# Copying x into the PSUM tile of h, and splitting 14 product tiles instead of 11, in a CIN recommendation tower

**Profiler page.** One profiled execution on the slowest core, in us unless ns is written; L12 is line 12 of the kernel. 1 busy time (PEld: TensorE's weight loads), 2 busy tenths in 40 slices (PEclk: granted clock), 3 DMA queues, 4 the chain that ended last, 5 costly groups with the idle time before them and its releaser, 6 DMA issues.

```text
span 2106.1 us, 27096 instructions
## 1 busy us (share of the span) xinstructions
PE 2039.9 (97%) x6728; PEld 1264.4 (60%) x6728; DVE 1863.6 (88%) x906; ACT 1674.0 (79%) x3095; POOL 1536.4 (73%) x772
## 2 busy tenths in 40 slices
PE   1799999999999999999999999999999999999999
PEld 1456666666666656656666666666666666666654
DVE  2899999999999999999999999999999999999981
ACT  3788888788788788788788788788888888878862
POOL 3678778778778778778778778777777877877740
PEclk9899999999999999999999999999999999999999
DMA  8787787777777777777778778778778778778720
GB/s 188 156 177 155 160 174 155 165 166 162 162 163 165 163 161 166 161 159 168 164 153 174 161 152 176 163 153 174 159 156 175 155 163 171 155 162 168 159 51 0
DMA packets 120866, 330.19 MB, mean 157 GB/s; under 512 B 25617, under 2 KB 42161, under 8 KB 120850
## 3 DMA queue, kind: packets, MB, share of 16 engines
q1 hardware_dynamic: 111746, 320.01, 70.9%
q0 software_dynamic: 8192, 8.40, 2.0%
q10 hardware_dynamic: 912, 1.59, 0.2%
HBM read 313.12 MB, written 16.78 MB: 157 GB/s over the span
## 4 chain that ended last, share of the span: by engine, by line
PE 60%; POOL 17%; issue 14%; DVE 6%; ACT 1%; DMA 1%; DVEq 1%; POOLq 0%; SPq 0%; ACTq 0%
PE acc L470 58%; POOL low L259 16%; DVE low L402 4%; DVE squares_parts L407 2%; PE h_a L532 0%; PE h_b L532 0%; PE acc L532 0%; DMA shifts<-x_twice 0%; ACT h_b L568 0%; DVE cut L394 0%; ACT acc L585 0%; ACT high L551 0%; DMA base_sb<-in_table_base 0%; DVEq L204 0%; DVE whole L394 0%
## 5 line engine op out<-in xcount | busy, mean ns | idle before, releaser
L259 POOL TENSOR_TENSOR low<-cut,high 128x1024 fp32r<-128x1024 f32 x448 | 1058.9, 2400 | 401.0 <-DVE low L402 348.7
L470 PE MATMUL acc<-whole,w_sb 128*128 128x512 f32 x2048 | 920.2, 592 | 0.0
L551 ACT ACTIVATE high<-cut 128x2048 fp32r<-128x2048 f32 (+1 forms) x384 | 681.1, 1774 | 246.0 <-DVE cut L394 243.0
L470 PEld LDWEIGHTS acc<-whole,w_sb 128*128 128x128 f32 x2048 | 387.7, 189 | 413.5 <-issue 398.5
L470 PE MATMUL acc<-high,w_high 128*128 128x512 f32 x1408 | 548.4, 470 | 64.0 <-DVE low L402 38.3
L247 POOL DMA_INDIRECT gath<-in_tables,rows_sb x256 | 465.2, 1817 | 112.5 <-issue 62.4
L394 DVE TENSOR_TENSOR cut<-h_b,shifts 128x2048 f32<-128x2048 f32 x192 | 438.5, 2284 | 12.4 <-ACT h_b L568 12.4
L470 PE MATMUL acc<-high,w_low 128*128 128x512 f32 x1408 | 438.6, 393 | 0.0
L394 DVE TENSOR_TENSOR whole<-h_a,shifts 128x2048 f32<-128x2048 f32 x192 | 438.4, 2283 | 0.0
L470 PE MATMUL acc<-low,w_high 128*128 128x512 f32 x1408 | 435.7, 391 | 0.0
L402 DVE TENSOR_TENSOR low<-cut,high 128x2048 fp32r<-128x2048 f32 x128 | 293.4, 2292 | 139.7 <-ACT high L551 137.7
(11 more groups left out here) (37 smaller groups left out, 671.4 us busy)
## 6 DMA issues: line engine op xcount, KB each, us to landing
shifts<-x_twice SPq DMA_DIRECT2D x512, 256.0 KB, 5.9
shifts<-x_twice SPq DMA_DIRECT2D x256, 512.0 KB, 8.6
x<-x_twice SPq DMA_DIRECT2D x256, 128.0 KB, 2.6
x_twice<-gath SPq DMA_DIRECT2D x256, 64.0 KB, 1.6
gath<-in_tables,rows_sb POOLq DMA_INDIRECT x256, 8.6
w_sb<-in_w_whole ACTq DMA_DIRECT2D x1, 576.0 KB, 6.8
shifts<-in_wt SPq DMA_DIRECT2D x1, 512.0 KB, 3.4
whole<-in_w_cut ACTq DMA_DIRECT2D x1, 448.0 KB, 5.9
```

What stands on the lines that cost most here:

```text
L259: op = pool.tensor_tensor(low[r][:, e, :], made(c, unit)[:, e, :], high[r][:, e, :].bitcast(f32), ALU.subtract)
L470: last = pe.matmul(acc[:, cols], w, x[:, cols], start=start, stop=stop)
L551: act.activation(high[r][:, 0:n, :], made(c, unit)[:, 0:n, :], ACT.Copy).then_inc(high_made, 1)
```

**Starting point.**

| quantity | value |
|---|---|
| time, median of 3 | 2108.23 us (2107.5 to 2108.28) |
| the profiled execution's own time | 2107.96 us |
| its span | 2106.1 us |
| busy: TensorE, VectorE, ScalarE, GpSimd | 2039.9, 1863.6, 1674.0, 1536.4 us |
| granted TensorE clock, mean | 0.995 |
| GpSimd idle before its lows, for VectorE's low | 348.7 us, 62 times |
| VectorE product, 128x2048 (mean of one) | 2284 ns |
| VectorE low, 128x2048 | 2292 ns |
| GpSimd low, 128x1024 | 2400 ns |
| ScalarE high, 128x2048 and 128x1024 (500 to 1500 us) | 1917 and 1058 ns |
| ScalarE spread of h_b (32 partitions), of h_a (64) | 1073, 1079 ns |
| ScalarE sum of one sample: activation, and reading its accumulator | 273, 202 ns |
| issue to landing: gather, store, load of x | 8.6, 1.6, 2.6 us |

**Reference program.**

```python
e = jnp.stack([tbl_0[ids[:, 0]], ..., tbl_31[ids[:, 31]]], axis=1)    # (1024, 32, 64)
# layer i of two; x0 = e, h = e at first, then the first 64 rows of layer 0's output
z = jnp.einsum('bhd,bmd->bhmd', h, x0).reshape(batch, H * M, dim)
out = jax.nn.relu(jnp.einsum('bcd,oc->bod', z, Ws[i]) + bs[i][None, :, None])
...
z = jnp.sum(jnp.concatenate(finals, axis=1), axis=-1)                 # 64 + 128 numbers a sample
h = jnp.concatenate([z, dense_ctx], axis=1)
h = jnp.maximum(h @ W_top1 + b_top1, 0.0)
h = jnp.maximum(h @ W_top2 + b_top2, 0.0)
y = h @ W_top3
```

**Modification.** Three more tiles are split (14, where 11 were): GpSimd's lows go from 7 to 9 and VectorE's from 4 to 5 tiles a chunk. ScalarE copies x into h_b (`lift`) between the uses of h_b as h, and the products of layer 0 read h_b; so h_b is now spread last, and h_a takes the four small activations. The squares' whole value is written over x. The sums of layer 1 are reduced from PSUM (acc1) and no longer from a copy in SBUF. The back four shift tiles have one buffer where they had two, and are loaded one chunk later. The orders on ScalarE and VectorE change with it: the square's high part and 12 of the 16 sums of layer 0 stand ahead of the high of b2, and VectorE's lows stand together at the end of its step.

```diff
-POOL_LOWS = {("b", 0): 2, ("b", 1): 2, ("b", 2): 1, ("l0", 1): 2}
-DVE_LOWS = {("a", 2): 2, ("l0", 0): 2}
+POOL_LOWS = {("b", 0): 2, ("b", 1): 2, ("b", 2): 2, ("b", 3): 1, ("l0", 1): 2}
+DVE_LOWS = {("a", 2): 2, ("a", 3): 1, ("l0", 0): 2}
...
-SUMS_EARLY = 8
+BACK = SHIFTS - FRONT
+SUMS_EARLY = 12
 RING_WHOLE = 4
-RING_SPLIT = 3
+RING_CUT = 3
 PARTS = 3
+SINGLES = 2
...
-        shifts = [sb(f"shifts{p}", [128, SHIFTS, COLS]) for p in range(2)]
+        front = [sb(f"front{p}", [128, FRONT, COLS]) for p in range(2)]
+        back = sb("back", [128, BACK, COLS])
         whole = [sb(f"whole{r}", [128, PAIR, COLS]) for r in range(RING_WHOLE)]
-        cut = [sb(f"cut{r}", [128, PAIR, COLS]) for r in range(RING_SPLIT)]
+        cut = [sb(f"cut{r}", [128, PAIR, COLS]) for r in range(RING_CUT)]
         high = [sb(f"high{r}", [128, PAIR, COLS], f32r) for r in range(PARTS)]
         low = [sb(f"low{r}", [128, PAIR, COLS], f32r) for r in range(PARTS)]
-        relu1 = sb("relu1", [OUTS, COLS])
-        squares = relu1[0:FIELDS, :]
+        high_one = [sb(f"high_one{r}", [128, 1, COLS], f32r) for r in range(SINGLES)]
+        low_one = [sb(f"low_one{r}", [128, 1, COLS], f32r) for r in range(SINGLES)]
...
-            if unit in SPLIT:
-                return cut[place(split_units, RING_SPLIT, c, unit)[0]]
+            if SPLIT.get(unit) == PAIR:
+                return cut[place(cut_units, RING_CUT, c, unit)[0]]
             return whole[place(whole_units, RING_WHOLE, c, unit)[0]]
 
-        def part(c, unit):
-            return place(split_units, PARTS, c, unit)[0]
+        def parts(c, unit):
+            if SPLIT[unit] == PAIR:
+                r, last = place(cut_units, PARTS, c, unit)
+                return high[r], low[r], last
+            r, last = place(single_units, SINGLES, c, unit)
+            return high_one[r], low_one[r], last
+
+        def squares_of(c):
+            return whole[RING_WHOLE - 2][0:FIELDS, 0, :] if is_first(c) else x4[0:FIELDS, :]
...
                 low_part(c, ("b", 2))
+                low_part(c, ("b", 3))
                 if exists(after(ahead(c))):
                     gather(after(ahead(c)))
...
-                    sp.wait_ge(squares_made, number(c) + 2)
+                    sp.wait_ge(squares_low_made, number(c) + 2)
                     wait_stored(ahead(c))
-                    if is_zero(c):
-                        sp.wait_ge(unit_made, count(pairs, (0, 1), ("l0", 1)))
-                    else:
-                        sp.wait_ge(unit_made, count(pairs, c, ("a", 0)))
+                    sp.wait_ge(unit_made, count(pairs, c, ("a", 0)))
                     load_x4(ahead(c))
-                    load_shifts(ahead(c), 0, PAIR, front0_in)
+                    load_front(ahead(c), 0)
                     sp.wait_ge(unit_made, count(pairs, c, ("a", 1)))
-                    load_shifts(ahead(c), PAIR, FRONT, front1_in)
+                    load_front(ahead(c), 1)
+                if exists(after(c)):
                     sp.wait_ge(unit_made, count(pairs, c, ("a", 3)))
-                    load_shifts(ahead(c), FRONT, SHIFTS, back_in)
+                    load_back(after(c))
                 if exists(after(ahead(c))):
                     store(after(ahead(c)))
...
-                    dve.wait_ge(x4_in, number(c) * (16 * GROUPS) + 16 * GROUPS)
+                    if is_first(c):
+                        dve.wait_ge(x4_in, number(c) * (16 * GROUPS) + 16 * GROUPS)
+                    else:
+                        dve.wait_ge(lifted, number(c) - 1)
                     dve.wait_ge(front0_in[p], c[0] * (16 * GROUPS) + 16 * GROUPS)
...
-                x = x4 if kind == "l0" else h_a if kind == "a" else h_b
+                if kind == "l0":
+                    x = x4 if is_first(c) else h_b
+                else:
+                    x = h_a if kind == "a" else h_b
                 a = x[:, :].rearrange("p (a n) -> p a n", a=1).to_broadcast([128, PAIR, COLS])
-                b = shifts[p][:, j * PAIR:(j + 1) * PAIR, :]
+                if j * PAIR < FRONT:
+                    b = front[p][:, j * PAIR:(j + 1) * PAIR, :]
+                else:
+                    b = back[:, j * PAIR - FRONT:(j + 1) * PAIR - FRONT, :]
...
                 dve.wait_ge(squares_made, number(c) + 1)
-                dve.tensor_tensor(squares_parts[2 * FIELDS:, :], squares, squares_parts[0:FIELDS, :].bitcast(f32),
+                dve.tensor_tensor(squares_parts[2 * FIELDS:, :], squares_of(c), squares_parts[0:FIELDS, :].bitcast(f32),
                                   ALU.subtract).then_inc(squares_low_made, 1)
 
             def sums1(c):
-                dve.wait_ge(acc1_free, number(c) + 1)
+                dve.wait_ge(relu1_made, number(c) + 1)
                 dve.tensor_reduce(feats1[:, bass.ds(number(c) * CHUNK, CHUNK)],
-                                  relu1[:, :].rearrange("p (b d) -> p b d", d=DIM),
+                                  acc1[:, :].rearrange("p (b d) -> p b d", d=DIM),
                                   mybir.AxisListType.X, ALU.add).then_inc(summed1, 1)
...
                 product(c, ("b", 1))
-                product(c, ("a", 1))
                 if not is_zero(c):
                     sums1(before(c))
+                product(c, ("a", 1))
                 product(c, ("b", 2))
                 product(c, ("b", 3))
                 product(c, ("a", 2))
                 product(c, ("a", 3))
                 if exists(ahead(c)):
                     product(ahead(c), ("l0", 0))
+                    product(ahead(c), ("l0", 1))
                 low_part(c, ("a", 2))
-                if exists(ahead(c)):
-                    product(ahead(c), ("l0", 1))
+                low_part(c, ("a", 3))
+                if exists(ahead(c)):
                     low_squares(ahead(c))
                     low_part(ahead(c), ("l0", 0))
...
-            def square(c):
+                act.activation(h[:, 0:n, :], made(c, unit)[:, 0:n, :], ACT.Copy).then_inc(high_made, 1)
+
+            def square_high(c):
                 act.wait_ge(x4_in, number(c) * (16 * GROUPS) + 16 * GROUPS)
                 if not is_zero(c):
                     act.wait_ge(unit_used, count(order, c, "squares", 1))
-                x = x4[0:FIELDS, :]
-                act.activation(squares, x, ACT.Square)
-                act.activation(squares_parts[0:FIELDS, :], x, ACT.Square)
-                act.activation(squares_parts[FIELDS:2 * FIELDS, :], x, ACT.Square).then_inc(squares_made, 1)
+                act.activation(squares_parts[0:2 * FIELDS, :], x4[0:2 * FIELDS, :], ACT.Square)\
+                    .then_inc(squares_high_made, 1)
+
+            def square_whole(c):
+                if not is_first(c):
+                    act.wait_ge(squares_high_made, number(c) + 1)
+                    act.wait_ge(lifted, number(c) - 1)
+                act.activation(squares_of(c), x4[0:FIELDS, :], ACT.Square).then_inc(squares_made, 1)
+
+            def lift(c):
+                act.wait_ge(unit_made, count(pairs, c, ("b", 3), back=2))
+                act.activation(h_b[:, :], x4[:, :], ACT.Copy).then_inc(lifted, 1)
+
+            def spread_a(c):
+                act.wait_ge(unit_used, count(order, c, L0[-1]))
+                if not is_zero(c):
+                    act.wait_ge(unit_made, count(pairs, c, ("a", 3), back=1))
+                for g in range(GROUPS):
+                    lo = HID + (g + 1) % 2 * FIELDS
+                    last = act.activation(h_a[g * FIELDS:(g + 1) * FIELDS, :], acc0[lo:lo + FIELDS, :],
+                                          ACT.Relu, bias=b0_sb[lo:lo + FIELDS, 0:1])
+                last.then_inc(h_a_ready, 1)
 
             def spread_b(c):
                 act.wait_ge(unit_used, count(order, c, L0[-1]))
                 if not is_zero(c):
-                    act.wait_ge(unit_made, count(pairs, c, ("b", 3), back=1))
-                for g in range(GROUPS):
-                    lo = HID + (g + 1) % 2 * FIELDS
-                    last = act.activation(h_b[g * FIELDS:(g + 1) * FIELDS, :], acc0[lo:lo + FIELDS, :],
-                                          ACT.Relu, bias=b0_sb[lo:lo + FIELDS, 0:1])
+                    if exists(after(c)):
+                        act.wait_ge(unit_made, count(pairs, after(c), ("l0", 1)))
+                    else:
+                        act.wait_ge(unit_made, count(pairs, c, ("b", 3), back=1))
+                for lo in (0, HID):
+                    last = act.activation(h_b[lo:lo + HID, :], acc0[HID:OUTS, :],
+                                          ACT.Relu, bias=b0_sb[HID:OUTS, 0:1])
                 last.then_inc(h_b_ready, 1)
-
-            def spread_a(c):
-                if not is_zero(c):
-                    act.wait_ge(unit_made, count(pairs, c, ("a", 3), back=1))
-                for lo in (0, HID):
-                    last = act.activation(h_a[lo:lo + HID, :], acc0[HID:OUTS, :],
```

(123 more changed lines are left out.)

**Forecast.** A loop of one chunk, from gather through store, x, ScalarE and GpSimd's lows to the next gather, was taken as the bound: links sum to 31.8 us, 64 times 31.75 plus 99 is 2,131; predicted 2,130 us, range 2,070 to 2,190.

**Effect.** New time over old: 1.0275, so slower.

The changed kernel takes 2165.62 us (median of 4 runs, 2164.39 to 2166.75), the kernel before beside it 2108.26 us: a ratio of 1.0275, 95% interval 1.0263 to 1.0288, so it is slower by 2.7%. One chunk repeats after 32.3 us (store to store, the mean of six chunks between 907.34 and 1101.07 us), in the kernel before after 31.4 us (six chunks between 912.87 and 1101.09 us). Sixty-four times the difference of 0.92 us is 59 us, and the time grew by 57: the loss is in the steady chunks, not at the start or the end.

What follows compares the result with a forecast made beforehand.

Steps and rivals of the forecast that it cites:

- TensorE sets the pace before, and three more split tiles take about 1 us a chunk off it: TensorE's matmuls: one chunk repeats after 31.32 us before; three more split tiles leave TensorE about 30.0 us.
- one tile was reckoned at 0.36: TensorE's matmuls for one tile: six at about 1.36 us when split, four at about 1.72 us when whole.
- The late gather closes a loop over x, and that loop sets the period: Gather behind GpSimd's ninth low: store, load of x, squares, sums, high, lows and next gather form a loop of 31.8 us.
- The loop is 31.75 us long: Loop from gather to next gather: its links sum to 31.8 us; 64 times 31.75 plus 99 gives 2,131 us.
- end of the gather to the store: Last gather's end to the store: estimated at 3 us with the load of the back shifts finished, 6.1 before.
- four gathers: GpSimd's gathers beside VectorE's four lows: 7.7 us for the four; one start takes 2.88 beside a low, otherwise 0.96.
- The way to the other side: the gathers slip into VectorE's gaps in 6 us, and the loop falls under 30.5: Gathers in 6 us; ScalarE's row and GpSimd's four lows then set about 30.9 us, 2,077 in all; faster overall 0.36.

**Why the prediction was right in its direction, in part by luck, and too small in its size.**

The main cause: the change makes a loop of one chunk about 32.2 us long, longer than the 31.4 us at which the kernel ran before. The loop goes from the end of a gather through the store, the load of x, the square, 12 sums and the high of b2 on ScalarE, and the lows of b2 and b3 on GpSimd, to the next gather, which stands behind those lows. With the gather taken one chunk further ahead, and nothing else changed, the changed kernel takes 2088.3 us and not 2165.6: the dependence on the gather costs 77 us, more than the whole loss of 57. The kernel before had the same chain, but without the sums ahead of the high and with one low behind it, not three; it had slack, for its square waited for VectorE's sums (94.2 us in 61 waits) and not for x.

- *TensorE sets the pace before, and three more split tiles take about 1 us a chunk off it.* Only in part. With 12 split tiles, b3 and a3 left whole, a chunk takes 30.5 us and TensorE is 96% of the chain. But that is 0.9 us less than with the 11 tiles before, where one tile was reckoned at 0.36: by these figures TensorE's own work before comes to about 30.9 of the 31.4 us (an estimate), and TensorE was 60% of the chain. By that estimate the rest was waiting; its weight loads waited for GpSimd's lows, for one (48.4 us in 61 waits, 18.4 of them in one). The saving of all three tiles never reached the time in the changed kernel, in which TensorE waits 1.65 us for GpSimd's low ahead of b0.
- *The late gather closes a loop over x, and that loop sets the period.* Right. Three edits that touch different links each gave back 58 to 77 us: the gather earlier (2088.3 us), the square moved behind the sums and the high (2107.6), the indices added earlier (2094.4).
- *The loop is 31.75 us long.* Here the step failed, in the terms of the sum. The links, as predicted and as the trace of one chunk shows them:

| link | predicted, us | measured, us |
|---|---|---|
| end of the gather to the store | 3.0 | 1.7 |
| store, and load of x until the square starts | 7.4 | 7.6 |
| square | 1.1 | 1.0 |
| 12 sums | 3.6 | 3.5 |
| high of b2 | 1.9 | 2.0 |
| lows of b2 and b3 | 7.1 | 7.0 |
| addition of the indices, and the wait behind it | no term | 3.1 |
| four gathers | 7.7 | 6.3 |
| sum | 31.8 | 32.2 |

  The term that was missing is the addition of the indices, which GpSimd makes ahead of the gathers. I had seen that a gather beside a VectorE low lasts 2.88 us and not 0.96, but not that this addition would be held in the same way: 2.28 us for 128x4 integers, 0.19 before, and 0.78 more until the first gather starts. The two other large errors run the other way: the 7.7 us are what two gathers held by a low and two free ones add up to, and the four took 6.3 from the first start to the last end; and the store, put at 3.0 us behind the last gather as an estimate that no row of before showed, came after 1.7. The measured period, 32.3 us on average, is 0.55 us above the predicted 31.75, and 64 times that is the 35 us between 2,131 and 2,166.

  That the sum came out so near, and on the right side, was luck: two terms that were 2.7 us too long stood in for one of 3.1 that was not there. With those two as measured, and still nothing for the addition, the sum is 29.1 us, below the 31.4 of before, and the forecast would have been a faster kernel. With the addition moved to the start of GpSimd's step, the changed kernel takes 2094.4 us and a chunk 31.1, less than before. So the loss against the kernel before hangs on the very link that the sum left out.

- *The way to the other side: the gathers slip into VectorE's gaps in 6 us, and the loop falls under 30.5.* The gathers nearly did, in 6.3 us, but the addition ahead of them kept the loop at 32.2. With b3 and a3 left whole, the addition and the gathers together took 6.6 us, now that they began beside a product that reads h_b from PSUM, and the kernel ran at 2066.4 us.

The Trainium skill, "SBUF — State Buffer", section "Who interferes with whom", states that a VectorE instruction with two SBUF inputs contends with a GpSimd instruction that reads SBUF, and that the order of issue decides which of two such instructions is blocked. The trace agrees for the addition of the indices: it starts 0.05 us behind VectorE's low and ends 0.05 us behind it; with the square moved behind the sums and the high, it starts 0.03 us ahead of that low and takes 0.19 us.

What stays open is what sets the 30.7 us a chunk once the gather is taken a chunk further ahead: GpSimd's own work (lows, addition and gathers, about 30.5 us together) or the row of highs and spreads on ScalarE. No run separates them.

**What to carry to other kernels.**

When an engine off the critical path is given more work, look for what it starts behind that work: here two more GpSimd lows stood in front of a gather whose data came back, through a store, a load and another engine's list, as the wait of those same lows. Sum such a loop link by link and divide by the chunks it spans; if the sum exceeds the period, start the transfer a chunk earlier, which gave back 77 us here. Give every instruction in the loop a term, however small it looks: the one of 0.19 us that had none took 2.28. Ask too whether the last of the added work pays: with 12 tiles split and not 14 the changed kernel ran at 2066.4 us, faster than with the gather moved. And place small GpSimd work that starts a transfer beside VectorE instructions with an operand in PSUM: the addition took 0.20 and 0.21 us there.

**What the runs showed of the hardware that was not expected.**

An addition of 128x4 integers on GpSimd took 0.19 us by itself and 2.28 us when it began 0.05 us behind a VectorE subtraction of two SBUF operands, which itself took 2.28: nearly the whole of VectorE's instruction was lost. When it began 0.03 us ahead of one, it took 0.19. And the gather's data were there sooner than I had estimated: the store began 1.7 us after the last gather's end, where it had been 6.1 us before, and the median from issue to landing fell from 8.6 to 3.4 us. I put that down to the load of the back shifts, which the later gathers no longer meet; with b3 and a3 whole, where the gathers begin 3.6 us after that load is issued and not 9.0, the median is 6.9 us. No run separates it.
